# Second router and last mixture in one stage with the shared experts first, tile steps of a recurrence in four parts, decays and keys made during the projections

**Profiler page.** The page is one execution under the profiler, slowest core; times in us unless marked ns, Lnnn a source line. Parts: engine busy times, 40 slices in busy tenths (PEclk is TensorE's granted clock), DMA queues, the critical chain, the costliest instruction groups (busy, mean ns, idle before and its releaser), DMA issues. The chain is left out here.

```text
span 1100.8 us, 20539 instructions
## 1 busy us (share of the span) xinstructions
PE 956.4 (87%) x8471; PEld 845.2 (77%) x8471; DVE 535.2 (49%) x918; ACT 288.9 (26%) x483; POOL 268.3 (24%) x196
## 2 busy tenths in 40 slices
PE   8989757568959999998698795984999999999997
PEld 6756544345849998987595785864999999999997
DVE  1652774556460121110410896135667766676764
ACT  0331211001212211111233683112233323323331
POOL 0024200000023454452000573031224232232420
PEclk9889866666859999999699796785999999999998
DMA  7000000000089899994200001002242331424211
GB/s 279 1 1 0 1 2 3 3 3 26 7 326 322 296 328 309 319 316 114 53 1 0 4 1 58 1 1 97 100 133 85 96 122 73 145 73 116 102 44 45
DMA packets 22919, 110.17 MB, mean 100 GB/s; under 512 B 4646, under 2 KB 12518, under 8 KB 17224
## 3 DMA queue, kind: packets, MB, share of 16 engines
q0 software_dynamic: 8736, 61.35, 16.4%
q1 hardware_dynamic: 14120, 47.91, 12.9%
HBM read 101.71 MB, written 7.53 MB: 99 GB/s over the span
## 5 line engine op out<-in xcount | busy, mean ns | idle before, releaser
L1631 PE MATMUL moe_pu<-hi,moe_whi 128*128 128x392 f32 (+1 forms) x408 | 107.5, 345 | 4.7 <-DVE moe_wlo L1689 4.7
L1631 PE MATMUL moe_pu<-hi,moe_wlo 128*128 128x392 f32 (+1 forms) x408 | 107.4, 345 | 0.0
L1631 PE MATMUL moe_pu<-lo,moe_whi 128*128 128x392 f32 (+1 forms) x408 | 107.1, 344 | 0.0
L1365 PE MATMUL moe_ps<-moe_xt,moe_wt_area 128*128 128x128 f32 x832 | 99.6, 279 | 0.0
L1365 PEld LDWEIGHTS moe_ps<-moe_xt,moe_wt_area 128*128 128x128 f32 x832 | 97.6, 196 | 0.1
L1377 PE MATMUL moe_ps<-moe_wt_area,moe_hid 128*128 128x256 f32 x416 | 93.9, 379 | 0.0
L1454 DVE TENSOR_SCALAR moe_yb<-moe_ps,row_gates 128x256 f32<-128x256 f32 x26 | 12.6, 484 | 161.6 <-PE moe_ps L1377 155.1
L1711 DVE TENSOR_TENSOR moe_hlo<-moe_hid,moe_hhi 128x784 fp32r<-128x784 f32 (+1 forms) x51 | 65.2, 1279 | 47.4 <-ACT moe_hhi L1681 47.4
L1377 PEld LDWEIGHTS moe_ps<-moe_wt_area,moe_hid 128*128 128x128 f32 x416 | 77.1, 190 | 9.4
L1705 DVE TENSOR_TENSOR moe_act_out<-moe_pu,moe_act_out 128x392 f32<-128x392 f32 (+1 forms) x102 | 57.5, 563 | 53.8 <-PE moe_pu L1631 53.3
L1597 POOL CAST moe_whi<-raw 128x1536 fp32r<-128x1536 f32 x16 | 23.5, 1467 | 232.5 <-PE moe_pd L1644 212.4
(11 more groups left out here) (328 smaller groups left out, 1700.2 us busy)
## 6 DMA issues: line engine op xcount, KB each, us to landing
moe_spread<-gate_rows SPq DMA_DIRECT2D x17, 1184.0 KB, 6.5
raw<-in_moe SPq DMA_DIRECT2D x17, 768.0 KB, 7.7
x_rows<-raw SPq DMA_DIRECT2D x5, 256.0 KB, 2.2
moe_wt_area<-sums SPq DMA_DIRECT2D x5, 256.0 KB, 4.2
raw<-in_wqkv SPq DMA_DIRECT2D x1, 1024.0 KB, 5.3
r<-in_patches SPq DMA_DIRECT2D x2, 432.0 KB, 4.3
k<-in_patches SPq DMA_DIRECT2D x1, 864.0 KB, 5.6
w<-in_patches SPq DMA_DIRECT2D x1, 864.0 KB, 7.3
```

What stands on the lines that cost most here:

```text
L1365: last = pe.matmul(pu[b % 2][j // 4][:, j % 4, :], up_at(wt[b % WB], k, j), xt[b % 2][:, k, :], start=(k == 0), stop=(k == KH - 1))
L1631: last = pe.matmul(pu[j][:, 0:w], up_at(wt[b], k, j), xt[:, k, at], start=(n == 0), stop=(n == 5))
```

**Starting point.**

- median of 3 runs: 1097.84 us (1093.99 to 1101.40)
- the profiled execution: its own time, its span: 1102.55 us, 1100.8 us
- mean granted TensorE clock: 0.881
- TensorE busy, with its weight loads beside it: 956.4 us (87%), 845.2 us (77%)
- VectorE, ScalarE, GpSimd busy: 535.2, 288.9, 268.3 us

**Computes.**

```python
h = tokens(x)                                  # 32 images x 37 tokens, 256 channels, layer norm
# layer 0: recurrence (16 heads of 16 channels), then 8 experts, the best 2 of each token
xx = shifted(xn) - xn
r, k, v = (xn + xx*(maa + lora)) @ W           # and decay w = exp(-exp(time_decay + tanh(xw @ w1) @ w2))
def step(S, ins):                              # over the 37 tokens of an image
    kv = k_t[:, None] * v_t[None, :]
    y_t = r_t @ (S + u * kv)
    return w_t * S + kv, y_t
h = h + layernorm(y) @ W_o
h = h + mixture0(layernorm(h))
# layer 1: differential attention, then 32 experts, the best 6 of each token, and shared ones
h = h + attention(layernorm(h))
x = layernorm(h)
shared = (silu(x @ shared_gate.T) * (x @ shared_up.T)) @ shared_down.T
p = softmax(x @ router_weight.T)
top = top_k(p + e_score_bias, 6); gates = p[top] / sum(p[top])
h = h + sum_over_top(gates * (silu(x @ gate_e.T) * (x @ up_e.T)) @ down_e.T) + shared
```

**Modification.** The decays to chunk ends and the keys are made in `phase_tokens`, on VectorE between the mixing steps of the projections, and their zeros on GpSimd. In `phase_wkv`, `outer` and `apply` are each cut into four parts of 128 matmuls, with head sums between parts. `phase_route` for layer 1 and `phase_experts` become one stage, `phase_tail`: the shared experts are unit 0, without gates, and their work is listed among the gate computation on VectorE; the first two units' weights are split on GpSimd early in the stage. The turned gates are stored and spread while that unit runs. Buffers are shared to make room, and the order of the weights in HBM follows.

```diff
+                def leave(p):
+                    dve.wait_ge(left_step, LEN - 1 - p)
+                    dve.tensor_tensor(left[:, :, :, p], left[:, :, :, p + 1],
+                                      w_rows[:, :, 2 + p:2 + p + LEN + 1:LEN], ALU.mult).then_inc(left_step, 1)
+                def arrive(p):
+                    dve.wait_ge(reach_step, p)
+                    dve.tensor_tensor(reach[:, :, :, p], reach[:, :, :, p - 1],
+                                      w_rows[:, :, p:p + 2 * LEN + 1:LEN], ALU.mult).then_inc(reach_step, 1)
+                def fades(first, end):
+                    for p in range(first, end):
+                        leave(LEN - 1 - p)
+                        arrive(p)
+                def place_keys(step):
+                    if step == 0:
+                        dve.wait_ge(evacuated, 2 * STREAMS)
+                        dve.wait_ge(left_step, LEN)
+                        dve.tensor_tensor(whole[:, :, :], left[:, :, :, 0], w_rows[:, :, 1:LEN + 2:LEN], ALU.mult).then_inc(keys_step, 1)
+                        dve.tensor_tensor(keys[0][:, :, 1:LEN + 1], k_rows[:, :, 1:LEN + 1], left[:, :, 0, :], ALU.mult).then_inc(keys_step, 1)
+                    elif step == 1:
+                        dve.tensor_tensor(keys[1][:, :, LEN + 1:2 * LEN + 1], k_rows[:, :, LEN + 1:2 * LEN + 1], left[:, :, 1, :],
+                                          ALU.mult).then_inc(keys_step, 1)
+                        dve.wait_ge(keys_step, 1)
+                        dve.tensor_tensor(keys[0][:, :, 0], k_rows[:, :, 0], whole[:, :, 0], ALU.mult).then_inc(keys_step, 1)
+                    else:
+                        dve.wait_ge(keys_step, 4)
+                        dve.tensor_tensor(keys[1][:, :, 0:LEN + 1], keys[0][:, :, 0:LEN + 1],
+                                          whole[:, :, 1:2].to_broadcast([P, ROWS, LEN + 1]), ALU.mult).then_inc(keys_done, 1)
+                dve.memset(left[:, :, :, LEN - 1], 1.0).then_inc(left_step, 1)
+                dve.memset(reach[:, :, :, 0], 1.0).then_inc(reach_step, 1)
                 for f in range(1, 4):
                     for s in S2:
                         apply_mix(f, s)
+                        if f == 1 and s == 2:
+                            dve.wait_ge(decay_done, STREAMS)
+                        if f == 1 and s >= 2:
+                            fades(1 + 2 * (s - 2), 3 + 2 * (s - 2))
+                        elif f == 2:
+                            fades(5 + 2 * s, min(7 + 2 * s, LEN))
+                        elif f == 3 and s < 3:
+                            place_keys(s)
...
+                        if (f, s) == (1, STREAMS - 1):
+                            pool.wait_ge(decay_done, STREAMS)
+                            pool.memset(keys[0][:, :, LEN + 1:BLK], 0.0)
+                            pool.memset(keys[1][:, :, 2 * LEN + 1:BLK], 0.0).then_inc(padded, 1)
...
-    TURN_HS, STATE_AT = 4, (10, 17)
+    STATE_AT = (14, 24)
+    PARTS = 4
...
-                def outer(half):
-                    pe.wait_ge(turned_done, 3 * GROUPS // 2)
-                    if half:
-                        pe.wait_ge(state_added, 2 * half)
-                    for bound in range(2):
-                        for g in range(GROUPS):
+                def outer(half, part):
+                    if part == 0:
+                        pe.wait_ge(turned_done, 3 * GROUPS // 2)
+                        if half:
+                            pe.wait_ge(state_added, 2 * half)
+                    for bound in (part // 2,):
+                        for g in range(part % 2 * GROUPS // 2, (part % 2 + 1) * GROUPS // 2):
...
-                def apply(half):
-                    pe.wait_ge(faded_ready, 2)
-                    pe.wait_ge(cleared, 2)
-                    pe.wait_ge(masked, 2 * (half + 1))
-                    for g in range(GROUPS):
+                def apply(half, part):
+                    if part == 0:
+                        pe.wait_ge(faded_ready, 2)
+                        pe.wait_ge(cleared, 2)
+                        pe.wait_ge(masked, 2 * (half + 1))
+                    for g in range(part * GROUPS // PARTS, (part + 1) * GROUPS // PARTS):
...
-                for step, until in ((outer, 8), (apply, 10), (turn_y, 13)):
-                    step(0)
-                    while done < until:
+                for step in (outer, apply):
+                    for part in range(PARTS):
+                        step(0, part)
                         head_sums(done)
                         done += 1
-                for step, until in ((outer, 15), (apply, 17), (turn_y, NP)):
-                    step(1)
-                    while done < until:
-                        head_sums(done)
-                        done += 1
+                turn_y(0)
+                for extra in range(3):
+                    head_sums(done)
+                    done += 1
+                for step in (outer, apply):
+                    for part in range(PARTS):
+                        step(1, part)
+                        if part % 2:
+                            head_sums(done)
+                            done += 1
+                    head_sums(done)
+                    done += 1
+                turn_y(1)
+                while done < NP:
+                    head_sums(done)
+                    done += 1
...
-                for p in range(LEN):
-                    leave(LEN - 1 - p)
-                    arrive(p)
-                    if p in (2, 5, 8):
-                        multiply(p // 3)
-                dve.wait_ge(left_step, LEN)
-                dve.tensor_tensor(whole[:, :, :], left[:, :, :, 0], w[:, :, 1:LEN + 2:LEN], ALU.mult).then_inc(keys_step, 1)
-                dve.wait_ge(padded, 1)
-                dve.wait_ge(turned, GROUPS // 2)
-                dve.tensor_tensor(keys[0][:, :, 1:LEN + 1], k[:, :, 1:LEN + 1], left[:, :, 0, :], ALU.mult).then_inc(keys_step, 1)
-                dve.tensor_tensor(keys[1][:, :, LEN + 1:2 * LEN + 1], k[:, :, LEN + 1:2 * LEN + 1], left[:, :, 1, :],
-                                  ALU.mult).then_inc(keys_step, 1)
-                dve.wait_ge(keys_step, 1)
-                dve.tensor_tensor(keys[0][:, :, 0], k[:, :, 0], whole[:, :, 0], ALU.mult).then_inc(keys_step, 1)
-                dve.wait_ge(padded, 2)
-                dve.wait_ge(keys_step, 4)
-                dve.tensor_tensor(keys[1][:, :, 0:LEN + 1], keys[0][:, :, 0:LEN + 1],
-                                  whole[:, :, 1:2].to_broadcast([P, ROWS, LEN + 1]), ALU.mult).then_inc(keys_ready, 1)
-                dve.wait_ge(reach_step, LEN)
+                multiply(0)
+                multiply(1)
                 dve.tensor_tensor(faded[:, :, 0:2 * LEN], r[:, :, 1:1 + 2 * LEN],
                                   reach[:, :, 0:2, :].rearrange("p r c x -> p r (c x)"), ALU.mult).then_inc(faded_ready, 1)
                 dve.tensor_tensor(faded[:, :, 44:44 + LEN], r[:, :, 1 + 2 * LEN:SEQ], reach[:, :, 2, :], ALU.mult).then_inc(faded_ready, 1)
+                multiply(2)
                 for h in range(2):
...
+def phase_tail(nc, c, weights):
+    S2 = range(STREAMS)
+    E, top, units = 32, 6, 17
+    UP, DOWN, acts = 4, 2, 2
     WIDTH = KH * UP * P + DOWN * C
-    EXP = 2 if gated else 1
+    LOOPS = (units - 3) // 2
...
+                for b in range(2):
+                    load_weights(b, b)
+                for b in range(2):
+                    sp.wait_ge(w_split, b + 1)
+                    load_weights(b + 2, b)
+                sp.wait_ge(rows_done, len(THIRDS))
+                sp.dma_start(c.gate_rows[:, :, :].rearrange("u o (a t) -> (u o a) t", a=2), c.gates[0:E, :]).then_inc(c.gates_stored, 16)
                 sp.wait_ge(c.gates_stored, 16)
-                for b in range(2):
-                    spread_gates(b, b)
-                with sp.Fori(0, (units - 2) // 2) as it:
+                spread_gates(1, 1)
+                spread_gates(2, 0)
...
+                pool.wait_ge(rms_steps, 2)
+                over_rms(pool, S2[-1], o_normed_pool)
+                for b in range(2):
+                    pool.wait_ge(loaded[b], 16)
+                    split(b, b)
+                for s in S2:
...
+                pe.wait_ge(lo_done, STREAMS)
+                pe.wait_ge(w_split, 1)
+                go_up(0, 0, 0)
+                go_up(0, 0, 1)
+                go_down(0, 0, 0)
+                go_up(0, 0, 2)
+                turn_gates()
+                go_down(0, 0, 1)
+                pe.wait_ge(w_split, 2)
+                go_up(1, 1, 0)
+                go_down(0, 0, 2)
+                def body(i, b, filled, more):
                     for ch in range(E_CHUNKS):
                         if ch + 1 < E_CHUNKS:
-                            go_up(i, b, pair, ch + 1)
+                            go_up(i, b, ch + 1)
                         elif more:
-                            pe.wait_ge(split_done, i + 2)
```

(154 more changed lines are left out.)

502 lines of the change are left out of this document (138 added, 364 removed).

**Outcome.** Change in run time: -4.8%.

| | before | after |
|---|---|---|
| median | 1099.5 us (4 runs, 1093.99 to 1101.4) | 1046.31 us (4 runs, 1046.16 to 1046.63) |
| ratio, with its 95% interval | | 0.9524 (0.9487 to 0.9561) |
| span of the profiled execution | 1100.8 us | 1044.8 us |
| mean granted TensorE clock | 0.881 | 0.911 |
| TensorE busy | 956.4 us (87%) | 938.8 us (90%) |

A forecast was written before the change was run, and what follows sets the result against it. It took TensorE's instruction supply and VectorE's waits to bound the recurrence, and the gate chain to leave TensorE nearly idle before the last mixture: 1097.8 - 24 + 1 - 11 = 1064 us, 1046 to 1082 eight times in ten.

The forecast's parts named there:

- Tile blocks: In the recurrence, 16 quarters at 3.7 us with head sums, plus some 8 us for turning y, replace 82: 15 less.
- Start of the recurrence: Where the recurrence begins, TensorE no longer waits 5.1 us for keys: 5 us less.
- End of the recurrence: Behind the last tile steps of the recurrence, fewer head sums remain: perhaps 4 us less.
- Decays and keys during the projections: Some 12 us of VectorE work moves to the projections, where VectorE is mostly idle: 1 us charged.
- The last layer: Before the last mixture, shared experts start near 742 us, 19 us earlier, without waiting for gates; 11 us gained net.
- the charge: In the last layer, about 7 us returns as shared work's stalls for VectorE, and 1 for transposes and gate broadcast.

**Why the prediction came true, and where it was short.**

**The main cause.** The kernel became 53 us faster (0.9524, interval 0.9487 to 0.9561) mostly because the recurrence shrank from 135.0 to 100.1 us. Head sums now stand between quarters of the tile steps, and the decays and keys are made during the projections. With the blocks undivided and all else changed, the kernel took 1069.3 us and the recurrence 121.0 us: dividing is worth 20.9 us. With decays and keys put back into the recurrence it took 1064.9 us, and the recurrence 116.1 us: they are worth 16.0 us, so the two overlap by 2 us. With the recurrence's change alone the kernel took 1066.3 us, 33 us less than the kernel before beside it (ratio 0.9678). With the joined last layer alone it took 1083.5 us, 13.8 us less (0.9874).

The forecast of 34 us less (1064 us, 1046 to 1082) was right in direction and in the places of the gain, and too small by 18 us. That 1046.3 still lay in its range, by 0.3 us, was luck: a repeat on another chip gave 1044.4 us, outside it.

**Tile blocks: 15 us forecast, 11.3 measured.** The tile steps of the two halves of the rows make sixteen quarters of 128 small matmuls. The step was that each costs about 3.7 us with its head sums, because TensorE's instruction supply catches up during head sums. It held in the first half of the rows, where a head sum follows every quarter: eight quarters took 27.1 us, 3.4 each, and the same work with four head sums took 35.8 before. It failed in the second half, where a head sum follows only every second quarter: eight quarters took 35.0 us, 4.4 each, against 35.9 before. There the gaps of 1.9 to 2.2 us stay, and VectorE waits 4.9 to 7.2 us each time. The remaining 1.8 us were gained between the halves. What binds in the first half is not shown by itself: TensorE's gaps of 0.3 to 0.7 us there are waits for nothing visible or for ScalarE, and only one of 0.2 us is put down to VectorE. But VectorE, without a wait from 135 to 181 us, set much the same pace with its work for each head sum.

That supply paces these steps is the reading of three facts. In the second half a new run of 128 steps starts only every 3.5 to 4.0 us, though 128 steps run in 1.6 to 1.9 us there. With 2048 steps more the kernel's blocks took 74.0 us more, of which 31.7 fell in `outer`, with the same gaps; the other 43.1 fell in `apply`, at 31 ns a step with no gap, and are not explained (the stretch between the halves was 0.8 shorter). And from 140 to 215 us of the changed kernel the instruction queue moved 17 packets of 0.28 MB together, 16 KB each, for some 4,250 matmuls and weight loads, 250 a packet.

The Trainium skill's page "Runtime: NRT & Kernel Launch", section "Instruction fetch mechanics", says that instructions arrive "in 16 KiB blocks (256 instructions)". By it, as an estimate, a block holds 128 steps with their weight loads, and the runs of 128 between gaps agree. The same section calls the cost of a block's boundary mostly hidden; here the measurement decides, with gaps of 2 us.

**Start of the recurrence: 5 us forecast, 12.8 measured.** This is the first term that was mis-sized. The forecast took only the one wait that the profile put down to the keys, 5.1 us. But VectorE's 11.5 us of decays and keys stood ahead of all its other work. The trace of the kernel before has a second wait right behind, 3.7 us for the products that VectorE had put off, and the turning of eight blocks took 1.9 us there and not 1.0, at a lower granted clock (0.62 from 127 to 154 us):

```profile
140.27 1.97 PE L584 MATMUL wkv_pq<-ident_p,wkv_keys 128*128 128x128 f32 x8 [5.11 <-DVE wkv_keys L753]
145.90 1.51 PE L635 MATMUL wkv_pa<-wkv_q,head_ones 128*128 128x352 f32 x2 [3.66 <-DVE wkv_z L716]
```

With decays and keys put back into the changed kernel both waits came again, 5.6 and 3.7 us, and the start took 12.4 us longer.

**End of the recurrence: 4 us forecast, 10.8 measured.** The second mis-sized term. What follows the last block fell from 20.5 to 9.7 us, since ten head sums remained there and now four do, each with its products and an addition on VectorE. With the blocks undivided and ten head sums behind them it was 20.6 us again. That stretch stood in the timeline of before, at some 2 us a head sum.

**The clock, which the forecast did not have.** In the first half of the rows TensorE now runs at 2.4 GHz: the granted clock from 140 to 176 us is 1.00, where it was 0.67 in the first half before. Eight head sums took 13.1 us there; before, the four of that half took 11.7, and in the run with doubled steps, at 0.66 and 0.59, the same eight took 24.7. The second half of the rows fell to 0.50, 1.2 GHz, with its gaps of 2 us, and was at 0.55 before. So the clock rose only where a head sum stood behind every quarter. In the Trainium skill, the page "Advanced Engine Details and Errata", section "Clock Domains", says that the array's clock is gated to 1.2 GHz when idle. That agrees with the start of the recurrence before (0.62 from 127 to 154 us, with waits of 4.0, 5.1 and 3.7 us); in the second half the clock was low though TensorE was busy for 22 of 36 us.

**Decays and keys during the projections: 1 us charged, 0.3 measured.** The bonus product began at 121.13 us before and at 121.44 us after. VectorE had the room.

**The last layer: 11 us forecast, 11.5 measured in the profiles and 13.8 in runs.** The first unit's work starts 19.3 us earlier, as said (21.5 us behind the last router product before, 2.25 now). The stretch from there to the end grew by 7.7 us, where 8 were charged, but the charge has the wrong make-up. It put 7 us on the shared experts' work, which would wait for VectorE beside the gate chain. TensorE waited there only 0.7 us for the gates and 0.2 us for ScalarE, and turned them in 1.4 us. The large piece came later, at the first unit with gates: 3.5 us for VectorE, and behind it 6 us at 1.2 GHz (0.87 us for two matmuls, not 0.52). That is not the gates' trip to HBM and back alone. They had landed by 725.73 us, and VectorE's two operations on them then took 5.5 us, where the same two take 2.0 elsewhere, while GpSimd split weights. In the repeat of the changed kernel the two took 2.9 us, TensorE did not wait, and the stretch grew by 2.7 us only; in the four other profiles with the joined stage it grew by 6.3 to 6.4 us, with the wait of 3.5 us and the two operations at 5.4 to 5.5 us. So the forecast's 8 us came near by a wait that it did not name.

**What is left.** Three profile stretches that the change leaves alone became 9.8 us shorter together. The opening of the second router, 62.7 us before and 56.7 us after, took 59.1 to 61.0 us in six other profiles, with either code; first mixture and attention, 355.5 before and 348.9 after, took 347 to 351 in the others. So these two profiles lie at the ends of what one code shows. But the 53 us are not a chance of two executions: four executions of the changed kernel and seven of the kernel before, on another chip, gave the same ratio, 0.9524. The two halves alone save 33 and 14 us, 47 of 53; their intervals are 5 to 6 us wide to either side, so whether the last 6 us are an interaction was not settled, and their cause is open.

**What to carry to other kernels.**

A wait that the profile shows behind a block of work was here only a lower bound of what moving the block earned (5.1 us shown, 12.8 earned): count also the work that stood queued behind it, and what remains after the last block. Where the trace shows gaps between runs of small matmuls that wait for nothing visible, put long matmuls between the runs, and at every run. With one behind every 128 steps, half of the rows took 27.1 us and not 35.8, at a higher clock; with one behind every 256 steps it took 35.0 us and not 35.9. Where a value is needed only late, as a gate, start the part of the work that does not need it first. Of 19.3 us hidden in this way 2.7 to 7.7 came back in the profiles; in five of six the largest piece was a wait where the value was first used.

**What the runs showed of the hardware.**

- 128 tile steps (13x32 to 32x32) run in 1.3 to 1.7 us at a granted clock of 1.00 and in 1.6 to 1.9 us at 0.50, but a new run of 128 starts only every 3.5 to 4.0 us (as 180.15 to 183.61 us). The gap of about 2 us between runs shrinks to 0.3 to 0.7 us with a head sum of 1.4 to 1.9 us at every quarter.
- VectorE is slowed while GpSimd splits the weights. In the changed kernel GpSimd worked from 725.71 to 731.35 us, and two operations of VectorE took 2.30 and 3.23 us, where the same ones take 0.98 us a little later or earlier. From 700 to 1000 us, 28 operations of these two lines of the kernel ran for over half of their time beside GpSimd's split and took 1.78 to 3.23 us; 59 ran without it and took 0.97 to 0.99 us.

```profile
719.64 0.98 DVE L1625 TENSOR_TENSOR tail_hlo<-tail_oT,tail_hhi 128x784 fp32r<-128x784 f32 x1 [0.98 <-ACT tail_hhi L1563]
...
725.73 2.30 DVE L1637 TENSOR_TENSOR tail_oT<-tail_stream_area,tail_oT 128x800 f32<-128x800 f32 x1 [1.75 <-DMA tail_stream_area<-gate_rows]
728.97 3.23 DVE L1625 TENSOR_TENSOR tail_hlo<-tail_oT,tail_hhi 128x800 fp32r<-128x800 f32 x1 [0.94 <-ACT tail_hhi L1563]
```

- Projections with the same matmuls ended between 121 and 134 us in different profiles. The granted clock was the difference seen (0.71 against 0.83 from 80 to 100 us, and 0.78 against 1.00 from 100 to 120 us, in the longest), while TensorE's waits hardly differed. One kernel's runs spread over 15 us (1058.51 to 1073.87). A difference of a few microseconds between two stretches needs more than one profile.
